# The first norm's reciprocal deviation: from a power on GpSimd to three Newton steps on VectorE

## The chip, the cores and the metric

The kernel runs on one core of a Trainium2 chip. The metric is the device time of one execution in microseconds. Before the change it is 922.28 us, the median of three runs (920.81 to 924.07).

## The reference

One transformer layer on x of 8 batches, 512 tokens and 128 channels, in float32: an attention of the delta-rule kind with a norm, and a mixture of experts (64 experts of 88 hidden units, 8 chosen for each token, 2 shared) with a norm.

```python
x = layernorm(x + attn(x, Wq, Wk, Wv, Wb, conv_q, conv_k, conv_v, g, Wo))   # the first norm
x = layernorm(x + ffn(x, gate_w, gate_bias, Wg, Wu, Wd, Sg, Su, Sd))        # the last norm

def layernorm(x):
    m, v = mean(x, -1), var(x, -1)
    return (x - m) / sqrt(v + 1e-5)

def ffn(x):
    rw = route(x @ gate_w.T)                  # sigmoid, 4 of 8 groups, top 8, normalised weights
    routed = sum over e of rw[:, e] * mlp(x, Wg[e], Wu[e], Wd[e])
    return routed + mlp(x, Sg, Su, Sd)
```

## The kernel before

The program has three parts. In the first part each of the eight batches (four tiles of 128 tokens) goes through projection, convolution, attention, first norm and router; the normed rows are then scattered to rows_dram, sorted by expert. In the second part 72 groups of four tiles go through the experts, and their results are scattered to y_dram. In the third part the eight results of a token are summed and normed.

The order of the first part is written out by hand. AT gives each operation a place in a batch's time, CYCLE = 145 shifts one batch against the next, and `walk` sorts the operations of all batches by these places and issues them on each engine in that order. So a batch's norm and router stand in an engine's queue among the attention of the next batch. Every engine takes its queue strictly in order; semaphores connect the engines.

The operations around the change, in the order of their places:

- wo (310): TensorE adds the attention's output projection to the residual in bank bb (line 1132).
- mom (314): VectorE's `moments`: four bn_stats from PSUM (line 607), four bn_aggr (line 611) into mean_var, then var_eps = variance + 1e-5 (line 614), which raises ve_done.
- rstd (315): GpSimd's `inverse_std`: rstd = var_eps ** -0.5 (line 380), 128 x 4 numbers. GpSimd's queue is a sorted list of its own: the 32 scatters of each batch (line 389) at the places of SPREAD, and the eight powers at 315. Sixteen scatters of the batch before stand ahead of a power and sixteen behind it.
- cpt1 of the batch after (171, that is 316 on this batch's count): VectorE's masked copy into inv_t (line 676).
- shift (319): VectorE's `shifted`: -mean * rstd (line 618), after a wait for rstd_done; raises nmr_done.
- vb of the batch after (180): beta times v (line 647); then masked copies (lines 672, 676), dot products (line 656).
- x1 (323): ScalarE norms the four tiles, x * rstd + shift, into rows (line 487), after a wait for nmr_done; raises x1_done.
- x1t (324): TensorE transposes the four normed tiles (line 1042 into bank ba); x1t_c, logits and tanh follow, and then the router r0 to r8 and key0 to key2 on VectorE (lines 775 to 879), which end in the slots and weights that the scatters need (at_done, meta_done).

z2 is TensorE's product (line 1037 into fb) that stands behind x1t in its queue, for the inverse of the batch after. The attention's own norm over a head (rms, rnewt0 to rnewt2, on) already has its inverse root by VectorE: `seed` makes half of x and the first guess by a shift and a subtraction on the bits, and `newton` is one step of three instructions, each with a wait for the one before. Part three uses `moments`, `inverse_std` and `shifted` as well, on pairs of tiles.

In the last batch no attention follows. There the shared experts' work of earlier batches (SHARED, `shared`) is sorted in between; its sum into rows is line 917.

Of the kernel before, what the change touches and what calls it, by code (L numbers as in the profile page):

```python
# [9 lines left out]
ALU = mybir.AluOpType  # L10
# [4 lines left out]
P = 128  # L15
# [4 lines left out]
NT = L // P  # L20
# [65 lines left out]
          o=287, osq=289, rms=292, rnewt0=293, rnewt1=294, rnewt2=296, on=301, to=305, to_c=307, res=295, wo=310,  # L86
          mom=314, rstd=315, shift=319, x1=323, x1t=324, x1t_c=331, logits=334, tanh=342, sc=367, r0=343, r1=344, r2=350,
          r3=352, r4=353, r5=357, r6=362, r7=368, rank=370, r8=377, key0=379, key1=382, key2=385)
# [13 lines left out]
def block_program(nc, x_tok, x_chan, Wq, Wk, Wv, Wb, conv_q, conv_k, conv_v, g_rms, Wo, gate_wT, gate_bias,  # L102
                  experts, shared_guT, shared_downT, consts, masks, places, out):
    with ExitStack() as ctx:
        def sb(name, shape, dt=F32):
            return ctx.enter_context(nc.sbuf_tensor(name, shape, dt))
# [34 lines left out]
        def by_tile(ap):  # L141
# [58 lines left out]
        mean_var = [sb(f"mean_var{n}", [P, NT, 2]) for n in range(2)]  # L200
        var_eps, rstd, shift = ([sb(f"{m}{n}", [P, NT]) for n in range(2)] for m in ("var_eps", "rstd", "shift"))
        group_sum, group_rank, group_on = sb("group_sum", [P, 32]), sb("group_rank", [P, 32]), sb("group_on", [P, 32], I32)
        top8 = sb("top8", [P, NT, 8])
# [14 lines left out]
            sx_done sd_mm ksd_done osd_done y_done tr_mm u_done o_done osq_done t_done orms_done orr_done on_done  # L218
            ont_mm ont_done res_mm wo_mm st_done mv_done ve_done rstd_done nmr_done x1_done x1t_mm x1t_done
            logit_mm route_step tanh_done score_done  # L220
            pick_done e24_done w_done ws_done wi_done rw_done ka_done ta_done rank_mm ranked_done
# [4 lines left out]
            xq_in0 xq_in1 xq_in2 xq_in3 xt_mm xt_done gu_mm sil_done hid_done own_done both_done at_w_done go_done  # L226
            ht_mm ht_done ye_mm ye_done half_zero ys0 ys1 ys2 ys3
# [148 lines left out]
        @block.gpsimd  # L376
        def _(pool):
            def inverse_std(b, tiles=NT):
                pool.wait_ge(S.ve_done, b + 1)
                pool.tensor_tensor(rstd[b % 2][:, 0:tiles], var_eps[b % 2][:, 0:tiles], minus_half[:, 0:tiles],  # L380
                                   ALU.pow).then_inc(S.rstd_done, 1)

            def scatter(a, n):
                i, k = n // TOPK, n % TOPK
                if n == 0:
                    pool.wait_ge(S.x1_done, a + 1)
                    pool.wait_ge(S.at_done, a + 1)
                    pool.wait_ge(S.meta_done, a + 1)
                pool.indirect_dma_start(rows_dram, bass.IndirectOffsetOnAxis(ap=slot_of(a)[:, i, k:k + 1], axis=0),  # L389
                                        rows[:, NT * a + i, :], None).then_inc(scat[a], 16)  # L390

            pool.memset(minus_half[:, :], -0.5)
            pool.memset(half[:, :], 0.5).then_inc(S.half_set, 1)
            pool.wait_ge(S.places_in, 16)
            pool.wait_ge(S.half_set, 1)
            for _, a, n in sorted([(a * CYCLE + AT["rstd"], a, -1) for a in range(B)]
                                  + [(a * CYCLE + at, a, n) for a in range(B) for n, at in enumerate(SPREAD)]):
                if n < 0:
                    inverse_std(a)
                else:  # L400
                    scatter(a, n)

            for q in range(QUADS):
                pool.wait_ge(S.go_done, q + 1)
                pool.wait_ge(S.ye_done, q + 1)
                for i in range(4):
                    t = 4 * q + i
                    pool.indirect_dma_start(y_dram, bass.IndirectOffsetOnAxis(ap=go_to[:, t:t + 1], axis=0),  # L408
                                            y_sb[q % YRING][:, i, :], None, bounds_check=B * L * PLACES - 1,
                                            oob_is_err=False).then_inc(ys[q % YRING], 16)  # L410
            for u in range(PAIRS):
                if u >= 2:
                    pool.wait_ge(S.ln2_done, u - 1)
                inverse_std(B + u, 2)

# [171 lines left out]
        def _(dve):  # L587
# [16 lines left out]
            def moments(b, r, tiles=NT):  # L604
                n = b % 2
                for i in range(tiles):
                    ins = dve.bn_stats(stats[:, i, :], r[:, i, :])
                ins.then_inc(S.st_done, 1)
                dve.wait_ge(S.st_done, b + 1)
                for i in range(tiles):  # L610
                    ins = dve.bn_aggr(mean_var[n][:, i, :], stats[:, i, :])
                ins.then_inc(S.mv_done, 1)
                dve.wait_ge(S.mv_done, b + 1)
                dve.tensor_scalar(var_eps[n][:, 0:tiles], mean_var[n][:, 0:tiles, 1], LN_EPS, None, ALU.add).then_inc(S.ve_done, 1)  # L614

            def shifted(b, tiles=NT):
                dve.wait_ge(S.rstd_done, b + 1)
                dve.scalar_tensor_tensor(out=shift[b % 2][:, 0:tiles], in0=mean_var[b % 2][:, 0:tiles, 0], scalar=-1.0,
                                         in1=rstd[b % 2][:, 0:tiles], op0=ALU.mult, op1=ALU.mult).then_inc(S.nmr_done, 1)

            def steps(a, op):
# [128 lines left out]
                if op == "shift":  # L750
                    if a >= 2:
                        dve.wait_ge(S.x1_done, a - 1)
                    shifted(a)
                router(a, op)

            def router(b, op):
# [73 lines left out]
                if op == "r8":  # L830
# [8 lines left out]
                    dve.tensor_reduce(weight_sum[:, :], by_token(tour1), AX.X, ALU.add).then_inc(S.ws_done, 1)  # L839
                    dve.wait_ge(S.ws_done, 2 * b + 1)  # L840
                    dve.tensor_scalar(weight_sum[:, :], weight_sum[:, :], 1e-20, None, ALU.add).then_inc(S.ws_done, 1)
                    dve.wait_ge(S.ws_done, 2 * b + 2)
                    dve.reciprocal(weight_inv[:, :], weight_sum[:, :]).then_inc(S.wi_done, 1)
                    dve.wait_ge(S.wi_done, b + 1)
                    dve.scalar_tensor_tensor(out=by_token(rw), in0=by_token(tour1), scalar=ROUTED_SCALE,
# [17 lines left out]
                if op == "key1":  # L863
                    dve.wait_ge(S.kb2_done, b + 1)
                    for i in range(NT):
                        ins = dve.max(top_b[:, i * TOPK:(i + 1) * TOPK], key_b[:, i * E:(i + 1) * E])
                    ins.then_inc(S.tb_done, 1)
                    dve.wait_ge(S.ka_done, b + 1)
                    for i in range(NT):
                        ins = dve.max(top_a[:, i * TOPK:(i + 1) * TOPK], key_a[:, i * E:(i + 1) * E])  # L870
                    ins.then_inc(S.ta_done, 1)
                if op == "key2":
                    dve.wait_ge(S.tb_done, b + 1)
# [3 lines left out]
                    dve.wait_ge(S.ta_done, b + 1)  # L877
                    dve.wait_ge(S.low_done, b + 1)
# [97 lines left out]
            for n in range(QUADS + 4):  # L976
# [11 lines left out]
                if n < QUADS:  # L988
# [3 lines left out]
                    dve.tensor_tensor(own[m], row[:, :, C_S:C_S + TOPK].bitcast(U32),  # L992
                                      row_id[:, tiles_of(q)].unsqueeze(2).broadcast_to([P, 4, TOPK]), ALU.is_equal).then_inc(S.own_done, 1)
                    dve.wait_ge(S.own_done, q + 1)
# [4 lines left out]
                    dve.wait_ge(S.at_w_done, q + 1)  # L999
                    dve.tensor_scalar(go_to[:, 4 * q:4 * q + 4], w_at[q % 4][:, :, 1], float(NOWHERE), None, ALU.add).then_inc(S.go_done, 1)  # L1000
# [14 lines left out]
            for n in range(PAIRS + 2):  # L1015
# [11 lines left out]
                if 0 <= n - 2 < PAIRS:  # L1027
                    u = n - 2
                    if u >= 2:
                        dve.wait_ge(S.ln2_done, u - 1)  # L1030
                    shifted(B + u, 2)

# [329 lines left out]
```

## Time and profile before

| what | us |
|---|---|
| median of three runs | 922.28 |
| the profiled execution | 918.53 |
| its span, first to last instruction | 916.7 |
| TensorE busy (matmul) | 718.8 |
| VectorE busy | 533.0 |
| GpSimd busy | 561.5 |
| ScalarE busy | 257.9 |
| granted TensorE clock, mean of the span | 0.905 |

The profile gives one execution. Busy time counts instructions at work, not waits. Times in the rows are microseconds from the span's start, and an instruction's idle time stands in brackets with what ended it. Starts on an engine can lie ahead of the end of the instruction before, since instructions are pipelined. PE is TensorE, DVE is VectorE, ACT is ScalarE, POOL is GpSimd.

### The profile page before, as it was taken

The page shows a single profiled execution, that of the slowest core. Times are in us where ns is not written, and L with a number is a line of the kernel's source. Part 1 is how long each engine was busy: PE and PEld are TensorE (multiplying, and loading weights), DVE is VectorE, ACT ScalarE, POOL GpSimd, SP SyncE. Part 2 cuts the span into 40 slices and gives each one's busy share as a digit, 9 for nine tenths or more (in the row PEclk, how much of TensorE's full clock was granted, in tenths as well). Part 3 has the DMA queues.
Part 4 walks back from the last instruction along what each step waited for, and adds up shares of the span by engine and source line. Part 5 has one row for each costly group of instructions (what it writes and reads, how often), then busy time and mean ns, then how long its engine had stood idle before and what let it go on. Part 6 is the DMA issues. An engine that isn't in the chain of part 4 may idle for free.

```text
span 916.7 us, 16566 instructions
## 1 busy us (share of the span) xinstructions
PE 718.8 (78%) x4598; PEld 613.2 (67%) x4598; DVE 533.0 (58%) x1902; ACT 257.9 (28%) x627; POOL 561.5 (61%) x574
## 2 busy tenths in 40 slices
PE   3789898989898977776789788879878788772485
PEld 2577686867676856443469687779878777762475
DVE  2357978798888887563248545444444444430374
ACT  1233232323232322120225323233232323220022
POOL 0000277777777776777606777777777777777322
PEclk9899998999898989697899999998999999995699
DMA  7203041414142331114335444444443444311794
GB/s 183 79 2 92 18 146 62 147 59 149 61 148 83 114 104 59 58 55 129 90 84 154 124 124 114 106 108 104 107 114 104 117 115 104 91 33 32 280 406 151
DMA packets 96602, 101.05 MB, mean 110 GB/s; under 512 B 22312, under 2 KB 80414, under 8 KB 96515
## 3 DMA queue, kind: packets, MB, share of 16 engines
q1 hardware_dynamic: 72035, 61.56, 23.9%
q0 software_dynamic: 21504, 36.75, 12.0%
q10 hardware_dynamic: 2976, 1.69, 0.7%
q8 instruction: 41, 0.67, 0.3%
q14 instruction: 46, 0.38, 0.1%
HBM read 56.14 MB, written 45.88 MB: 111 GB/s over the span
## 4 chain that ended last, share of the span: by engine, by line
PE 26%; issue 21%; DVE 20%; POOL 20%; DMA 7%; ACT 3%; ACTq 2%; POOLq 1%; DVEq 0%; SPq 0%
POOL y_dram L408 20%; DMA out<-arena 3%; PE fc L1037 3%; PE fa L1037 2%; PE pa L1062 2%; PE pb L1062 2%; DMA y_dram<-arena 2%; PE fb L1037 2%; PE ba L1042 2%; DVE arena L672 2%; PE bb L1037 1%; PE bb L1196 1%; DVE arena L676 1%; PE fb L1186 1%; PE pb L1180 1%
## 5 line engine op out<-in xcount | busy, mean ns | idle before, releaser
L408 POOL DMA_INDIRECT y_dram<-arena x288 | 282.0, 979 | 116.1 <-issue 84.7
L389 POOL DMA_INDIRECT rows_dram<-rows x256 | 256.0, 1000 | 98.4 <-issue 77.5
L1244 PE MATMUL bb<-weights,arena 88*128 x768 | 107.8, 291 | 62.8 <-ACT arena L557 61.8
L1244 PEld LDWEIGHTS bb<-weights,arena 88*128 88x128 f32 x768 | 95.6, 199 | 75.7 <-issue 75.3
L557 ACT ACTIVATE arena<-bb 128x512 f32<-128x512 f32 x72 | 43.0, 597 | 227.9 <-DMA y_dram<-arena 225.9
L380 POOL TENSOR_TENSOR rstd<-var_eps,minus_half 128x2 f32<-128x2 f32 (+1 forms) x24 | 23.2, 967 | 133.0 <-DVE var_eps L614 109.8
L983 DVE COPY arena<-ba 88x512 f32<-88x512 f32 x48 | 32.8, 684 | 58.2 <-PE ba L1254 50.6
L1037 PE MATMUL fb<-arena 128*128 128x128 f32 x384 | 52.8, 280 | 12.3 <-DVE arena L672 12.0
L1037 PEld LDWEIGHTS fb<-arena 128*128 128x128 f32 x384 | 47.2, 191 | 22.0 <-issue 11.3
L1062 PE MATMUL pa<-tap,xc 128*128 128x384 f32 (+1 forms) x128 | 48.1, 500 | 14.5 <-DMA g_col<-g_rms 14.5
L1037 PEld LDWEIGHTS fc<-arena 128*128 128x128 f32 x384 | 50.2, 198 | 9.8 <-issue 2.0
L1037 PE MATMUL fc<-arena 128*128 128x128 f32 x384 | 53.8, 285 | 1.9 <-ACT arena L469 1.4
L469 ACT ACTIVATE arena<-fb 128x512 f32<-128x512 f32 x40 | 23.9, 597 | 100.0 <-PE fb L1037 100.0
L1062 PE MATMUL pb<-tap,xc 128*128 128x384 f32 (+1 forms) x128 | 47.4, 495 | 0.0
L1254 PE MATMUL ba<-const,arena 128*88 128x128 f32 x288 | 46.5, 287 | 0.0
L1037 PE MATMUL fa<-arena 128*128 128x128 f32 x320 | 45.5, 288 | 0.8 <-ACT arena L458 0.8
L1007 DVE SCALAR_TENSOR_TENSOR arena<-fb,arena 128x88 f32<-128x88 f32 x72 | 18.9, 305 | 45.6 <-ACT arena L564 44.6
L672 DVE COPY_PREDICATED arena<-mask,fc 128x512 f32<-128x512 uint32 x40 | 29.1, 728 | 25.8 <-PE fc L1037 25.8
L1007 DVE SCALAR_TENSOR_TENSOR arena<-pa,arena 128x88 f32<-128x88 f32 x72 | 18.9, 305 | 41.6 <-ACT arena L564 40.6
L1037 PEld LDWEIGHTS fa<-arena 128*128 128x128 f32 x320 | 42.3, 206 | 1.2 <-ACT arena L451 1.2
L1062 PEld LDWEIGHTS pa<-tap,xc 128*128 128x128 f32 x128 | 23.3, 197 | 27.1 <-issue 18.0
L1267 PE MATMUL fb<-weights,arena 128*128 x192 | 40.7, 353 | 0.3 <-ACT arena L571 0.3
(259 smaller groups left out, 1472.0 us busy)
## 6 DMA issues: line engine op xcount, KB each, us to landing
arena<-y_dram SPq DMA_DIRECT2D x16, 1024.0 KB, 8.7
arena<-rows_dram SPq DMA_DIRECT2D x192, 76.0 KB
weights<-experts SPq DMA_DIRECT2D x16, 608.0 KB
arena<-rows_dram SPq DMA_DIRECT2D x192, 38.0 KB
y_dram<-arena POOLq DMA_INDIRECT x288
rows_dram<-rows POOLq DMA_INDIRECT x256, 2.4
rows_dram<-zero SPq DMA_DIRECT2D x8, 304.0 KB, 7.0
xc<-x_chan SPq DMA_DIRECT2D x8, 256.0 KB, 4.1
```

Of the source, the lines that this page charges most:

```text
L389: pool.indirect_dma_start(rows_dram, bass.IndirectOffsetOnAxis(ap=slot_of(a)[:, i, k:k + 1], axis=0), rows[:, NT * a + i, :], None).then_i ...
L408: pool.indirect_dma_start(y_dram, bass.IndirectOffsetOnAxis(ap=go_to[:, t:t + 1], axis=0), y_sb[q % YRING][:, i, :], None, bounds_check=B ...
L469: act.activation(z_sb, fb[:, :], ACT.Copy).then_inc(S.z_done, 1)
L557: act.activation(y_sb[q % YRING], by_tile(bb[:, :]), ACT.Copy).then_inc(S.ye_done, 1)
L672: dve.copy_predicated(by_tile(inv), mask_of(k, 0), by_tile(fc[:, :])).then_inc(S.inv_done, 1)
L983: dve.tensor_copy(hid_t[q % 2][0:I, :], ba[0:I, :]).then_inc(S.ht_done, 1)
L1007: ins = dve.scalar_tensor_tensor(out=hid[q % 2][:, i, :], in0=gate_up(q, i // 2)[:, i % 2, 1, :], scalar=w_at[q % 4][:, i, 0:1], in1=sil[q ...
L1037: mm = pe.matmul(blk(ps, i), lhs(i), rhs(i), start=True, stop=True)
L1062: mm = pe.matmul(ps[:, 0:m], xc[n][:, at:at + P], tap[:, k, 0:m], start=(k == KS - 1), stop=(k == 0))
L1244: mm = pe.matmul(blk(bb, i), blk(lhs, i)[0:I, :], weights[0:I, bass.ds(at[q][h][i] + 2 * I, D)], start=(h == 0), stop=(h == halves(q) - 1))
L1254: mm = pe.transpose(ba[0:I, i * P:(i + 1) * P], hid[q % 2][:, i, :], ident)
L1267: mm = pe.matmul(ps, blk(lhs, i), weights[:, bass.ds(at[q][h][i], 2 * I)], start=(h == 0), stop=(h == halves(q) - 1))
```

## The change

In the first part GpSimd has the scatters alone. At the place of shift, VectorE itself computes the inverse root of var_eps: `seed`, three times `newton`, a multiplication by -1 into rstd (since `newton` leaves the negative), and shift as mean times the negative root. The place rstd is dropped from AT. `inverse_std` remains for part three, where VectorE's wait for rstd_done is written at the call. Three new small buffers are added, and several semaphores are merged with others, with their counts changed to fit.

```diff
-          mom=314, rstd=315, shift=319, x1=323, x1t=324, x1t_c=331, logits=334, tanh=342, sc=367, r0=343, r1=344, r2=350,
+          mom=314, shift=319, x1=323, x1t=324, x1t_c=331, logits=334, tanh=342, sc=367, r0=343, r1=344, r2=350,
...
+        half_var, step_var, neg_rstd = sb("half_var", [P, NT]), sb("step_var", [P, NT]), sb("neg_rstd", [P, NT])
...
-            def inverse_std(b, tiles=NT):
-                pool.wait_ge(S.ve_done, b + 1)
+            def inverse_std(b, tiles):
+                pool.wait_ge(S.ve_done, B + b + 1)
                 pool.tensor_tensor(rstd[b % 2][:, 0:tiles], var_eps[b % 2][:, 0:tiles], minus_half[:, 0:tiles],
                                    ALU.pow).then_inc(S.rstd_done, 1)
...
             pool.wait_ge(S.half_set, 1)
-            for _, a, n in sorted([(a * CYCLE + AT["rstd"], a, -1) for a in range(B)]
-                                  + [(a * CYCLE + at, a, n) for a in range(B) for n, at in enumerate(SPREAD)]):
-                if n < 0:
-                    inverse_std(a)
-                else:
-                    scatter(a, n)
+            for _, a, n in sorted((a * CYCLE + at, a, n) for a in range(B) for n, at in enumerate(SPREAD)):
+                scatter(a, n)
...
-                inverse_std(B + u, 2)
+                inverse_std(u, 2)
...
-                dve.wait_ge(S.st_done, b + 1)
+                dve.wait_ge(S.st_done, 2 * b + 1)
                 for i in range(tiles):
                     ins = dve.bn_aggr(mean_var[n][:, i, :], stats[:, i, :])
-                ins.then_inc(S.mv_done, 1)
-                dve.wait_ge(S.mv_done, b + 1)
+                ins.then_inc(S.st_done, 1)
+                dve.wait_ge(S.st_done, 2 * b + 2)
                 dve.tensor_scalar(var_eps[n][:, 0:tiles], mean_var[n][:, 0:tiles, 1], LN_EPS, None, ALU.add).then_inc(S.ve_done, 1)
-            def shifted(b, tiles=NT):
-                dve.wait_ge(S.rstd_done, b + 1)
+            def shifted(b, tiles):
                 dve.scalar_tensor_tensor(out=shift[b % 2][:, 0:tiles], in0=mean_var[b % 2][:, 0:tiles, 0], scalar=-1.0,
                                          in1=rstd[b % 2][:, 0:tiles], op0=ALU.mult, op1=ALU.mult).then_inc(S.nmr_done, 1)
...
                 if op == "shift":
                     if a >= 2:
                         dve.wait_ge(S.x1_done, a - 1)
-                    shifted(a)
+
+                    dve.wait_ge(S.ve_done, a + 1)
+                    seed(var_eps[n][:, :], half_var[:, :], neg_rstd[:, :], S.lnr_done, 11 * a)
+                    for m in range(3):
+                        newton(half_var[:, :], neg_rstd[:, :], step_var[:, :], S.lnr_done, 11 * a + 2 + 3 * m)
+                    dve.wait_ge(S.lnr_done, 11 * (a + 1))
+                    dve.tensor_scalar(rstd[n][:, :], neg_rstd[:, :], -1.0, None, ALU.mult)
+                    dve.scalar_tensor_tensor(out=shift[n][:, :], in0=mean_var[n][:, :, 0], scalar=1.0,
+                                             in1=neg_rstd[:, :], op0=ALU.mult, op1=ALU.mult).then_inc(S.nmr_done, 1)
                 router(a, op)
...
+                    dve.wait_ge(S.rstd_done, u + 1)
                     shifted(B + u, 2)
```

## Rows read from the trace of the kernel before

**Rows 1.** The page, part 4: the chain that ended last, shares by engine.

```profile
PE 26%; issue 21%; DVE 20%; POOL 20%; DMA 7%; ACT 3%; ACTq 2%; POOLq 1%; DVEq 0%; SPq 0%
```

**Rows 2.** Timeline of DVE, batch 3: start, duration, line, out<-in, idle before.

```profile
214.64 0.41 DVE L614 TENSOR_SCALAR var_eps<-mean_var 128x4 f32<-128x4 f32 x1
214.72 0.73 DVE L676 COPY_PREDICATED arena<-mask,fa 128x512 f32<-128x512 uint32 x1
216.27 0.16 DVE L618 SCALAR_TENSOR_TENSOR shift<-mean_var,rstd 128x4 f32<-128x4 f32 x1 [0.82 <-POOL rstd L380]
...
222.75 0.73 DVE L672 COPY_PREDICATED arena<-mask,fc 128x512 f32<-128x512 uint32 x1 [0.34 <-PE fc L1037]
```

**Rows 3.** Timeline of POOL, the power of batch 3.

```profile
215.13 1.04 POOL L380 TENSOR_TENSOR rstd<-var_eps,minus_half 128x4 f32<-128x4 f32 x1
```

**Rows 4.** Timeline of ACT, the four activations x1 of batch 3.

```profile
216.47 1.50 ACT L487 ACTIVATE rows<-bb,shift,rstd 128x128 f32<-128x128 f32 x4 [0.79 <-issue]
```

**Rows 5.** Timeline of PE, x1t of batch 3 and the product z2 behind it.

```profile
218.03 0.66 PE L1042 MATMUL ba<-const,rows 128*128 128x128 f32 x4
218.52 1.06 PE L1037 MATMUL fb<-arena 128*128 128x128 f32 x8
```

**Rows 6.** Windows: stretch, its length, busy time by engine, granted clock, DMA.

```profile
210.50:222.70 12.20, 12.12 (x90) 10.76 (x91) 8.50 (x31) 5.82 (x15) 9.62 (x10) 1.00 0.53 187
222.70:241.00 18.30, 15.40 (x99) 11.93 (x97) 17.39 (x67) 4.21 (x11) 13.95 (x14) 0.98 0.18 61
```

**Rows 7.** Timeline of DVE, inverse root of the attention's norm, batches 3 and 1.

```profile
207.33 0.17 DVE L590 TENSOR_SCALAR half_rms<-rms_ss 128x16 f32<-128x16 f32 x1
...
207.62 0.21 DVE L593 TENSOR_SCALAR rms_r<-rms_r 128x16 uint32<-128x16 uint32 x1
207.86 0.18 DVE L598 TENSOR_TENSOR step_rms<-rms_r 128x16 f32<-128x16 f32 x1
...
209.75 0.69 DVE L744 SCALAR_TENSOR_TENSOR arena<-arena,rms_r 128x512 f32<-128x512 f32 x1
...
120.35 0.41 DVE L590 TENSOR_SCALAR half_rms<-rms_ss 128x16 f32<-128x16 f32 x1
...
122.91 0.69 DVE L744 SCALAR_TENSOR_TENSOR arena<-arena,rms_r 128x512 f32<-128x512 f32 x1
```

**Rows 8.** Waits, first part: who waited for whom, total us, times, longest.

```profile
POOL rstd L380 <- DVE var_eps L614: 91.1, 6, 83.6
DVE shift L618 <- POOL rstd L380: 5.1, 8, 0.9
PE fa L1108 <- DVE arena L686: 11.4, 7, 2.3
```

**Rows 9.** Timeline of DVE and PE, batch 1: the masked copy, x1t.

```profile
127.87 0.73 DVE L676 COPY_PREDICATED arena<-mask,fa 128x512 f32<-128x512 uint32 x1
...
131.12 0.60 PE L1042 MATMUL ba<-const,rows 128*128 128x128 f32 x4
```

**Rows 10.** Timeline, batches 6 and 7: copy or sum on DVE, x1t on PE.

```profile
347.85 0.73 DVE L676 COPY_PREDICATED arena<-mask,fa 128x512 f32<-128x512 uint32 x1
351.28 0.66 PE L1042 MATMUL ba<-const,rows 128*128 128x128 f32 x4 [0.36 <-ACT rows L487]
...
393.04 0.69 DVE L917 TENSOR_TENSOR rows<-rows,fc 128x512 f32<-128x512 f32 x1 [0.28 <-PE fc L1196]
397.63 0.60 PE L1042 MATMUL ba<-const,rows 128*128 128x128 f32 x4
```

**Rows 11.** Timeline: last batch's weights on DVE, POOL's first scatter of part two.

```profile
413.26 0.19 DVE L879 SCALAR_TENSOR_TENSOR rows<-top_a,low_b 128x32 uint32<-128x32 uint32 x1
...
483.39 1.00 POOL L408 DMA_INDIRECT y_dram<-arena  x1 [28.64 <-ACT arena L557]
```

**Rows 12.** PE's timeline, then a window (columns as in rows 6), batch 6.

```profile
342.10 0.66 PE L1042 MATMUL ba<-const,arena 128*128 128x128 f32 x4 [2.83 <-DVE arena L744]
...
344.00:346.00 2.00, 2.00 (x12) 2.00 (x11) 0.73 (x1) 0.00 (x0) 1.25 (x2) 0.50 0.28 84
```

More of the change, by code:

```diff
@@ L218, in block_program @@
             sx_done sd_mm ksd_done osd_done y_done tr_mm u_done o_done osq_done t_done orms_done orr_done on_done
[L219 removed]
+            ont_mm ont_done res_mm wo_mm st_done ve_done lnr_done rstd_done nmr_done x1_done x1t_mm x1t_done
             logit_mm route_step tanh_done score_done
[L221 removed]
+            pick_done e24_done w_done ws_done rw_done ka_done rank_mm ranked_done
             carry_done kb2_done tb_done low_done meta_done at_done scat04 scat15 scat26 scat3 scat7
@@ L225, in block_program @@
             row_done wcol_done id_done zero_pad
-            xq_in0 xq_in1 xq_in2 xq_in3 xt_mm xt_done gu_mm sil_done hid_done own_done both_done at_w_done go_done
+            xq_in0 xq_in1 xq_in2 xq_in3 xt_mm xt_done gu_mm sil_done hid_done both_done at_w_done go_done
             ht_mm ht_done ye_mm ye_done half_zero ys0 ys1 ys2 ys3
@@ L839, in router @@
                     dve.tensor_reduce(weight_sum[:, :], by_token(tour1), AX.X, ALU.add).then_inc(S.ws_done, 1)
-                    dve.wait_ge(S.ws_done, 2 * b + 1)
+                    dve.wait_ge(S.ws_done, 3 * b + 1)
                     dve.tensor_scalar(weight_sum[:, :], weight_sum[:, :], 1e-20, None, ALU.add).then_inc(S.ws_done, 1)
-                    dve.wait_ge(S.ws_done, 2 * b + 2)
-                    dve.reciprocal(weight_inv[:, :], weight_sum[:, :]).then_inc(S.wi_done, 1)
-                    dve.wait_ge(S.wi_done, b + 1)
+                    dve.wait_ge(S.ws_done, 3 * b + 2)
+                    dve.reciprocal(weight_inv[:, :], weight_sum[:, :]).then_inc(S.ws_done, 1)
+                    dve.wait_ge(S.ws_done, 3 * b + 3)
                     dve.scalar_tensor_tensor(out=by_token(rw), in0=by_token(tour1), scalar=ROUTED_SCALE,
@@ L870, in router @@
                         ins = dve.max(top_a[:, i * TOPK:(i + 1) * TOPK], key_a[:, i * E:(i + 1) * E])
-                    ins.then_inc(S.ta_done, 1)
+                    ins.then_inc(S.tb_done, 1)
                 if op == "key2":
-                    dve.wait_ge(S.tb_done, b + 1)
+                    dve.wait_ge(S.tb_done, 2 * b + 1)
                     dve.tensor_scalar(slot_of(b), top_b[:, :].rearrange("p (i k) -> p i k", k=TOPK).bitcast(U32), 11, None,
@@ L876, in router @@
                     dve.tensor_scalar(low_b[:, :], top_b[:, :].bitcast(U32), 255, None, ALU.bitwise_and).then_inc(S.low_done, 1)
-                    dve.wait_ge(S.ta_done, b + 1)
+                    dve.wait_ge(S.tb_done, 2 * b + 2)
                     dve.wait_ge(S.low_done, b + 1)
@@ L992, in _ @@
                     dve.tensor_tensor(own[m], row[:, :, C_S:C_S + TOPK].bitcast(U32),
-                                      row_id[:, tiles_of(q)].unsqueeze(2).broadcast_to([P, 4, TOPK]), ALU.is_equal).then_inc(S.own_done, 1)
-                    dve.wait_ge(S.own_done, q + 1)
+                                      row_id[:, tiles_of(q)].unsqueeze(2).broadcast_to([P, 4, TOPK]), ALU.is_equal).then_inc(S.at_w_done, 1)
+                    dve.wait_ge(S.at_w_done, 2 * q + 1)
                     dve.tensor_tensor(both[m], row[:, :, C_W:C_S].rearrange("p i (s k) -> p i s k", s=2),
@@ L998, in _ @@
                     dve.tensor_reduce(w_at[q % 4], both[m], AX.X, ALU.add).then_inc(S.at_w_done, 1)
-                    dve.wait_ge(S.at_w_done, q + 1)
+                    dve.wait_ge(S.at_w_done, 2 * q + 2)
                     dve.tensor_scalar(go_to[:, 4 * q:4 * q + 4], w_at[q % 4][:, :, 1], float(NOWHERE), None, ALU.add).then_inc(S.go_done, 1)
```

## Prediction

> **What bounds the kernel now.** I read the page first. The chain that ended last is shared out among TensorE, VectorE and GpSimd with no engine on top [rows 1], so an average decides nothing. The change lies in the first part, where eight batches (0 to 7) go through one hand-written order, one batch about every 43.4 us ((214.72 - 127.87) / 2) [rows 2, 9]. So I read one batch there, batch 3, on each engine in order of time.
>
> VectorE computes var_eps, does one masked copy for the next batch (its start 0.08 us after that of var_eps), then stands for 0.82 us until GpSimd's power is done, and multiplies out shift [rows 2]. GpSimd starts the power 0.08 us after var_eps has ended (214.64 + 0.41 = 215.05, then 215.13) and needs 1.04 us [rows 3]. ScalarE starts x1 0.04 us after shift has ended (216.43, then 216.47) and is done at 217.97 [rows 4]. TensorE's transposes of x1 (x1t) begin at 218.03 with no idle time noted, and the next product (z2) at 218.52 [rows 5]. From 210.5 to 222.7 us TensorE is busy 12.12 of 12.20 us; from there to 241 us VectorE is busy 17.39 of 18.30 us, and it begins that stretch with a masked copy that has waited 0.34 us for TensorE [rows 2, 6]. So the chain of a batch is: TensorE full, then VectorE full. x1t stands inside TensorE's full stretch, 0.06 us behind the end of x1. Whatever makes shift later makes TensorE wait, and VectorE's full stretch starts later by the same time.
>
> GpSimd does not set the pace. In six of the eight batches its power waits for var_eps; VectorE in turn waits 5.1 us for the power over all eight [rows 8].
>
> **What is removed.** GpSimd loses eight powers of 1.04 us. Who gains? The last batch's slots and weights are written at 413.26 + 0.19 = 413.45 us; the last scatter ends at 483.39 - 28.64 = 454.75 us, and then GpSimd has nothing for 28.64 us, until the second part's first results come from ScalarE [rows 11]. The 41.3 us between are 32 scatters. At the page's mean of 0.98 to 1.0 us and the issue time between two they fill it, so removing powers ahead of them brings the end forward by some 1 us at most, and nothing waits for it within those 28.64 us. I cost it at nothing; the cover is the shared expert's work on TensorE and ScalarE, and with that cover gone the gain would be the 1 us. VectorE loses its wait for GpSimd; that is in the sum below, which compares ends of shift.
>
> **What is added.** Per batch, between the masked copy and shift on VectorE: half, the shifted bits, the subtraction, nine Newton instructions and a multiplication by -1. No row has these on 128x4, but the first twelve run on 128x16 in the attention's norm: from the first to the start of what follows, 209.75 - 207.33 = 2.42 us in one batch and 122.91 - 120.35 = 2.56 us in another [rows 7]. Nine Newton instructions are 209.75 - 207.86 = 1.89 us of it, 0.21 us from start to start, where one takes 0.18 us: nearly all of it is fixed cost and the wait for the one before, so four columns for sixteen save little, and I take 2.42 us. Shift doesn't depend on the multiplication by -1 and starts 0.08 us behind it (as the masked copy behind var_eps); it takes 0.16 us [rows 2]. So shift ends 2.42 + 0.08 + 0.16 = 2.66 us after the first added instruction starts. From below the bound is 14 starts with no waits between, 14 x 0.08 = 1.1 us; from above the other batch's 2.8 us. The rows with the same chain of waits are the nearest: I keep 2.4 to 2.8 us for the range.
>
> **Batch 3.** The masked copy ends at 215.45, and an instruction with nothing to wait for starts a little ahead of that; I take 215.37. Shift would end at 218.03 instead of 216.43, x1 start at 218.07 and end at 219.57, x1t start at 219.63 instead of 218.03. TensorE stands 1.60 us in its full stretch. z2 needs beyond x1t only the next masked copy on VectorE, which comes behind shift and the product beta times v: started at about 217.95 and 218.6, done at 219.3, still ahead of x1t. The dot products and the rest of what is queued there come after that and end before the copy that waits for TensorE. So 1.60 us lie on the chain, TensorE is what is late next, and batch 4 has the same pattern.
>
> **The other batches.** Batch 1 stands for 0, 1, 2 and 5, where var_eps took 0.17 us and x1 had a bit more margin: copy from 127.87, first added instruction at 127.87 + 0.65, shift ended 2.66 us later at 131.18, x1 at 132.72, x1t from 132.78 instead of 131.12 [rows 9]: 1.66 us. Batch 6, where x1t waits for x1 already: 347.85 + 0.65 + 2.66 + 0.04 + 1.50 + 0.06 = 352.76 instead of 351.28: 1.48 us. Batch 7 has no masked copy there, but a sum for the shared expert from 393.04: 393.04 + 0.61 + 2.66 + 1.60 = 397.91 instead of 397.63, 0.28 us, since x1 had waited for ScalarE before [rows 10].
>
> **Sum.** 4 x 1.66 + 2 x 1.60 + 1.48 + 0.28 = 11.6 us. Merged semaphores, the second part and the last norm keep their instructions and order: 0. The profiled execution took 918.53 us, so it would be 930.1; the median of the runs shown lies 3.75 us above it, and the forecast for that is 922.28 + 11.6 = 933.9 us.
>
> **Rivals.** (a) Faster: the wait for GpSimd goes and the new instructions fit in its place. That decides at 14 instructions in 0.82 us, a start every 0.06 us. Then the 5.1 us of waiting go [rows 8]: 917 us. The dependent starts of 0.21 us speak against it [rows 7]. The Trainium skill, VectorE: DVE Perf Modes, section on the TRN2 errata, has 58 cycles and one per element at 0.96 GHz for an instruction from SBUF; an estimate from that page is 0.065 us for four columns and 0.9 us for all 14, which is about this rival's case. The same instructions at 0.17 us each and 0.21 from start to start disagree with it.
>
> (b) No change: TensorE makes up its 1.6 us while VectorE is the full one. For it: TensorE is busy 15.40 of 18.30 us in that stretch [rows 6]. Against it: that stretch begins with a copy that waits for TensorE's product behind x1t [rows 2]. 922 to 924 us.
>
> (c) Contention: scatters and VectorE's small instructions hold each other up. var_eps took 0.41 instead of 0.17 us beside a scatter [rows 2], half in the norm 0.41 us in one batch and 0.17 in another [rows 7]. The new chain has four of that kind (half, bits, subtraction, times -1): 4 x 0.24 x 8 = 7.7 us more, 941.6 us. As the two batches differ by 0.14 us over all twelve, I hold it for unlikely. The Trainium skill, SBUF — State Buffer, section Who interferes with whom, says that a tensor_scalar can take the port pair that VectorE shares with GpSimd and that the later of two is shut out until the other ends; the 0.41 us agree with that.
>
> (d) Clock: the hole in TensorE's full stretch drops its granted clock. TensorE idled for 2.83 us ahead of 342.10, and from 344 to 346 us the clock was 0.50, 1.2 of 2.4 GHz [rows 12]; eight products then take about twice their time, and 1.5 to 3 us are lost. In batches 0 to 6 that would be 10 to 20 us: 944 to 954 us. Against it: TensorE waits for the decay's sums 11.4 us in seven batches, 1.6 us each [rows 8], and full clock around such a hole is the rule in these stretches (0.98 from 222.7 to 241) [rows 6]. In one or two batches it would cost 2 to 5 us, which the range takes in.
>
> **How the numbers follow.** Forecast, 929 to 940 us: 0.70. Contention (c): 0.09. Clock (d): 0.08. Partly hidden, 925 to 929: 0.05, which also holds the case that the wait moves to another place and the change doesn't lengthen what it seems to. No change (b): 0.05. Faster (a): 0.03. The range from 926 to 944 us takes in the 2.4 and 2.8 us ends (-0.26 and +0.14 in seven batches), the spread of the runs of before (920.81 to 924.07), (c), and the mild form of (d). A measurement of this kernel can tell 0.3%, 2.8 us, from no change: faster 0.03, within 0.05, slower 0.92.
>
> **What the profile would show.** Right: VectorE's 14 instructions take 2.5 to 2.8 us a batch; x1t has about 1.6 us of idle time ahead of it in batches 0 to 5, put down to x1; GpSimd waits at the first scatter of a batch for slots and weights; batches are 45.0 us apart; the second part starts 11 to 12 us later. Wrong: x1t without idle time (b), the chain in under 1.5 us (a), 0.4 us for most instructions of one input (c), granted clock 0.5 behind x1t (d).

## The result, and the profile after

The changed kernel takes 932.82 us (median of 9 runs, 929.49 to 933.55); the kernel before, on the same chip, 922.48 us (10 runs). The ratio is 1.0102, interval 1.008 to 1.0124, about 9.4 us more. The profiled execution took 931.62 us with a span of 929.8 us, against 918.53 and 916.7. The mean granted clock of the span is 0.897 of full speed, against 0.905.

The page, parts 4 and 1: shares of the last chain (as [rows 1]), then busy time, share of the span and instructions of each engine.

```profile
PE 24%; DVE 23%; issue 22%; POOL 19%; DMA 6%; ACT 3%; ACTq 1%; POOLq 1%; DVEq 0%; SPq 0%
...
PE 720.5 (77%) x4598; PEld 616.4 (66%) x4598; DVE 547.4 (59%) x2006; ACT 259.2 (28%) x627; POOL 554.0 (60%) x566
```

GpSimd lost 7.5 us of busy time and VectorE gained 14.4; the shares alone don't say that the time rose. For that one reads a batch.

Timeline of VectorE in the kernel after, batch 3: start, duration, line, out<-in, idle before. These rows answer to [rows 2].

```profile
220.53 0.17 DVE L611 TENSOR_SCALAR var_eps<-mean_var 128x4 f32<-128x4 f32 x1
220.61 0.73 DVE L672 COPY_PREDICATED arena<-mask,fa 128x512 f32<-128x512 uint32 x1
221.24 0.15 DVE L587 TENSOR_SCALAR half_var<-var_eps 128x4 f32<-128x4 f32 x1
221.30 0.16 DVE L588 TENSOR_SCALAR neg_rstd<-var_eps 128x4 uint32<-128x4 uint32 x1
221.50 0.17 DVE L590 TENSOR_SCALAR neg_rstd<-neg_rstd 128x4 uint32<-128x4 uint32 x1
221.70 0.16 DVE L595 TENSOR_TENSOR step_var<-neg_rstd 128x4 f32<-128x4 f32 x1
221.90 0.16 DVE L597 TENSOR_TENSOR step_var<-step_var,half_var 128x4 f32<-128x4 f32 x1
...
223.47 0.40 DVE L755 TENSOR_SCALAR rstd<-neg_rstd 128x4 f32<-128x4 f32 x1
223.55 0.32 DVE L756 SCALAR_TENSOR_TENSOR shift<-mean_var,neg_rstd 128x4 f32<-128x4 f32 x1
...
228.38 0.42 DVE L779 SCALAR_TENSOR_TENSOR arena<-arena,bias_b 128x256 f32<-128x256 f32 x1 [0.86 <-ACT arena L496]
```

The new chain stands behind the masked copy, each Newton instruction starting some 0.2 us behind the one it depends on and itself 0.16 us long. From the copy's start to the end of shift it is 223.87 - 220.61 = 3.26 us; before it was 216.43 - 214.72 = 1.71 us, the wait for GpSimd included.

The last of these rows is the router's first instruction, with which VectorE's full stretch begins; it waits for tanh on ScalarE, which comes behind x1, x1t and the logits. The same instruction in the kernel before, batch 3:

```profile
220.93 0.42 DVE L775 SCALAR_TENSOR_TENSOR arena<-arena,bias_b 128x256 f32<-128x256 f32 x1 [0.65 <-ACT arena L499]
```

From the start of var_eps to this instruction it was 220.93 - 214.64 = 6.29 us [rows 2] and is 228.38 - 220.53 = 7.85 us now. Over the eight batches these differences add up to 11.0 us (1.40 to 1.68 us in batches 0 to 6, 0.14 us in batch 7). From the router's first instruction to the next batch's var_eps, the seven stretches together take 264.8 us before and 264.6 us after. So in this pair of executions practically all of the first part's lateness arises between var_eps and the router.

Timeline of TensorE in the kernel after, x1t of batches 1, 3 and 6, and what follows it in batch 3 (as [rows 5]).

```profile
134.14 0.65 PE L1047 MATMUL ba<-const,rows 128*128 128x128 f32 x4 [1.45 <-ACT rows L484]
...
225.47 0.66 PE L1047 MATMUL ba<-const,rows 128*128 128x128 f32 x4 [1.45 <-ACT rows L484]
225.97 1.06 PE L1042 MATMUL fb<-arena 128*128 128x128 f32 x8
226.86 1.06 PE L1147 MATMUL br<-router_w,arena 128*128 128x64 f32 x8
...
363.43 0.66 PE L1047 MATMUL ba<-const,rows 128*128 128x128 f32 x4 [1.76 <-ACT rows L484]
```

Where TensorE had no idle time, it now has 1.45 us. Over batches 0 to 6 the holes add up to 10.07 us; less the 0.36 us that batch 6 had before [rows 10], 9.7 us. That is a little less than the router's lateness.

Waits of the kernel after in the first part: who waited for whom, total us, times, longest.

```profile
POOL rows_dram L390 <- DVE rows L883: 130.8, 7, 107.2
ACT rows L484 <- DVE shift L756: 16.2, 8, 2.3
PE ba L1047 <- ACT rows L484: 10.1, 7, 1.8
```

GpSimd, with no power in its queue, waits for slots and weights ahead of a batch's first scatter: 107.2 us for the first batch and 130.8 - 107.2 = 23.6 us in the six waits after it. The second part's first scatter on GpSimd tells how much later everything is there; it answers to [rows 11].

```profile
495.15 1.00 POOL L405 DMA_INDIRECT y_dram<-arena  x1 [29.66 <-ACT arena L554]
```

It starts 495.15 - 483.39 = 11.76 us later in this pair of executions. GpSimd had then been idle since 465.49 us, for 29.66 us instead of 28.64.

### The profile page after: what moved, and what is told of

It reads as the page before. It is cut to its first block, busy times and chain, and to the rows that moved or that the text cites. A ratio compares the mean times of both kernels' runs of the same rounds, so it can differ in the third digit from the quotient of the medians.

```text
span 929.8 us, 16662 instructions
## 1 busy us (share of the span) xinstructions
PE 720.5 (77%) x4598; PEld 616.4 (66%) x4598; DVE 547.4 (59%) x2006; ACT 259.2 (28%) x627; POOL 554.0 (60%) x566
## 4 chain that ended last, share of the span: by engine, by line
PE 24%; DVE 23%; issue 22%; POOL 19%; DMA 6%; ACT 3%; ACTq 1%; POOLq 1%; DVEq 0%; SPq 0%
POOL y_dram L405 19%; DMA out<-arena 3%; PE fc L1042 2%; PE ba L1047 2%; PE pb L1067 2%; DMA y_dram<-arena 2%; DVE arena L668 2%; PE fb L1042 2%; PE fa L1113 1%; DVE arena L672 1%; PE bb L1042 1%; PE pa L1067 1%; PE bb L1201 1%; PE fa L1042 1%; DMA g_col<-g_rms 1%
## 5 line engine op out<-in xcount | busy, mean ns | idle before, releaser
L1249 PE MATMUL bb<-weights,arena 88*128 x768 | 110.1, 295 | 62.3 <-ACT arena L554 59.9
L1249 PEld LDWEIGHTS bb<-weights,arena 88*128 88x128 f32 x768 | 97.9, 203 | 74.2 <-issue 74.0
L1042 PE MATMUL fb<-arena 128*128 128x128 f32 x384 | 53.1, 281 | 11.7 <-DVE arena L668 11.4
L668 DVE COPY_PREDICATED arena<-mask,fc 128x512 f32<-128x512 uint32 x40 | 29.0, 726 | 23.6 <-PE fc L1042 23.6
L381 POOL TENSOR_TENSOR rstd<-var_eps,minus_half 128x2 f32<-128x2 f32 x16 | 14.8, 927 | 41.8 <-ACT arena L579 22.9
L1272 PE MATMUL pa<-weights,arena 128*128 x192 | 39.6, 345 | 0.0
```

Of the source, the lines that this page charges most:

```text
L668: dve.copy_predicated(by_tile(inv), mask_of(k, 0), by_tile(fc[:, :])).then_inc(S.inv_done, 1)
L1042: mm = pe.matmul(blk(ps, i), lhs(i), rhs(i), start=True, stop=True)
L1249: mm = pe.matmul(blk(bb, i), blk(lhs, i)[0:I, :], weights[0:I, bass.ds(at[q][h][i] + 2 * I, D)], start=(h == 0), stop=(h == halves(q) - 1))
L1272: mm = pe.matmul(ps, blk(lhs, i), weights[:, bass.ds(at[q][h][i], 2 * I)], start=(h == 0), stop=(h == halves(q) - 1))
```

## The experiments

Each ratio below is to the kernel before, in runs on the same chip.

**merge: the change without its main part.** The merged semaphores stay; the power goes back to GpSimd and shift to its old form.

```diff
+            for _, a, n in sorted([(a * CYCLE + 315, a, -1) for a in range(B)]
+                                  + [(a * CYCLE + at, a, n) for a in range(B) for n, at in enumerate(SPREAD)]):
+                if n < 0:
+                    inverse_std(a - B, NT)
...
-                    seed(var_eps[n][:, :], half_var[:, :], neg_rstd[:, :], S.lnr_done, 11 * a)
-                    for m in range(3):
-                        newton(half_var[:, :], neg_rstd[:, :], step_var[:, :], S.lnr_done, 11 * a + 2 + 3 * m)
...
+                    shifted(a, NT)
```

> The kernel after with the power put back on GpSimd in its old place, so that only the merged semaphores are left of the change. Theory (the later shift alone makes the time): no change against before, 922.5 us, within 1.5 us. Rival (the merged semaphores or their other counts make VectorE wait somewhere): 925 us or more, with new waits in the rows of the router or of the second part.

Measured: 920.71 us, ratio 0.9995 (0.997 to 1.0019), as the theory had it. The merged semaphores cost nothing that these runs can tell (from 3 us less to 2 us more by the interval), so the difference lies in what merge takes back: the chain on VectorE in place of GpSimd's power.

**n1 and n5: one Newton step, and five.** With one step the root is less exact. The counts of lnr_done, 11 for a batch, become 5 and 17.

```diff
-                    for m in range(3):
+                    for m in range(1):     # n5: range(5)
```

> The kernel after with one Newton step in place of three (the root is less exact by that): six instructions fewer of the chain, some 0.195 us from start to start each in the trace of after, 1.17 us a batch. Theory: the idle time ahead of x1t (1.29 to 1.45 us after the change) shrinks to 0.1 to 0.3 us, and seven batches give back 8.2 us: 924.6 us. Rival (the price is contention of VectorE's single-input instructions with the scatters, of which Newton steps have none): stays near 930 us or above.

> The kernel after with five Newton steps: six instructions more, 1.17 us a batch. Theory: idle time ahead of x1t near 2.6 us, 8.2 us more in seven batches: 941.0 us. Rival (clock): a hole that long in TensorE's full stretch drops the granted clock to 0.5 behind it, 1.5 to 3 us more a batch: 951 to 962 us.

Measured for n1: 925.46 us, ratio 1.0031 (1.001 to 1.0052), within 1 us of what the theory gave. In the waits of its first part TensorE's for x1 are nearly gone:

```profile
PE ba L1047 <- ACT rows L484: 0.8, 2, 0.7
```

From var_eps to the router's first instruction it is 6.49 us in five of the seven batches of n1, between the 6.16 to 6.29 us of batches 0 to 5 before and their 7.68 to 7.85 us in the kernel after: the time follows this stretch.

Measured for n5: 951.81 us, ratio 1.0299 (1.0255 to 1.0342). Two steps more are six instructions of 0.195 us; in seven batches 8.2 us. The ratio rose by 0.0197 from that of the change, 18.2 us (the intervals leave some 4 us either way). Most of the rest is seen behind x1t. Timeline of TensorE in n5, batch 3:

```profile
235.33 1.12 PE L1047 MATMUL ba<-const,rows 128*128 128x128 f32 x4 [2.54 <-ACT rows L484]
236.24 1.92 PE L1042 MATMUL fb<-arena 128*128 128x128 f32 x8
237.95 1.40 PE L1147 MATMUL br<-router_w,arena 128*128 128x64 f32 x8
```

The window of n5 behind that hole (columns as in [rows 6]):

```profile
236.00:238.00 2.00, 2.00 (x12) 2.00 (x11) 1.07 (x7) 0.90 (x2) 1.39 (x3) 0.50 0.20 52
```

The hole is 2.54 us here (2.46 to 2.88 over the batches), and the stretch behind it ran at a granted clock of 0.50, the lower level, 1.2 of 2.4 GHz. From the start of x1t to the end of br (the router's product) it is 237.95 + 1.40 - 235.33 = 4.02 us instead of 226.86 + 1.06 - 225.47 = 2.45 us above: 1.57 us more. VectorE's first instruction of the router comes 4.25 to 4.47 us behind x1t in batches 0 to 5, where it was 2.90 us in the kernel after, and 2.90 us in batch 6, where the clock stayed at 1.00. These six add up to 8.8 us; with the 8.2 us of the instructions that is 17 of the 18.2 us. In the kernel after, the same stretch behind a hole of 1.45 us ran at full clock, as it did in its other batches:

```profile
226.00:228.00 2.00, 2.00 (x19) 2.00 (x18) 1.05 (x7) 1.53 (x4) 1.40 (x2) 1.00 0.17 48
```

So the clock rival named a real cost, and n5 came out at the low end of the 951 to 962 us that it gave; the change itself, with its shorter holes, does not pay it behind x1t. The length of one hole alone does not tell, though. In the kernel before, TensorE's hole of 1.52 us ahead of the products for the decay's sums is followed by the lower clock, as holes of 1.50 to 1.53 us are in the other batches, with a second hole of 1.20 us or more between. Timeline of TensorE and the window behind:

```profile
238.78 2.20 PE L1108 MATMUL fa<-const,arena 128*128 128x2 f32 x16 [1.52 <-DVE arena L686]
242.19 1.12 PE L1042 MATMUL ba<-const,arena 128*128 128x128 f32 x4 [1.20 <-ACT arena L474]
242.00:244.00 2.00, 1.79 (x7) 1.39 (x8) 1.90 (x4) 0.13 (x1) 1.70 (x2) 0.50 0.11 39
```

**early: the chain one place ahead of the masked copy.**

```diff
-          mom=314, shift=319,
+          mom=314, shift=315,
```

> The kernel after with shift and its Newton steps at place 315, ahead of the masked copy of the batch after (316): the same instructions, 0.63 us earlier. Theory (x1's lateness makes the time): 0.63 us less in seven batches, 4.4 us: 928.4 us. Rival (VectorE's load in that stretch makes it, wherever shift stands in it): 932.8 us as after, since nothing is taken away and the masked copy is 2.4 us later.

Measured: 937.24 us, ratio 1.016 (1.0117 to 1.0203). Both expectations were missed: neither had counted that TensorE also waits for the masked copy. TensorE's and VectorE's timelines of this kernel, batch 3:

```profile
228.26 1.13 PE L1042 MATMUL fc<-arena 128*128 128x128 f32 x8 [1.92 <-DVE arena L672]
230.12 0.60 PE L1047 MATMUL ba<-const,rows 128*128 128x128 f32 x4
```

```profile
227.33 0.15 DVE L756 SCALAR_TENSOR_TENSOR shift<-mean_var,neg_rstd 128x4 f32<-128x4 f32 x1
227.40 0.72 DVE L672 COPY_PREDICATED arena<-mask,fa 128x512 f32<-128x512 uint32 x1
```

x1t has no idle time any more, but the product into fc, which stands ahead of it, waits 1.92 us for the masked copy that the chain has pushed back. The hole moved forward in TensorE's queue and grew from 1.45 to 1.92 us. From var_eps to the router's first instruction it is now 8.17 to 8.56 us, and 10.06 us in batch 1, where the granted clock fell to 0.53 from 136 to 138 us (behind a hole of 2.08 us; behind one of 2.15 us in batch 2 it stayed at 1.00).

**pooldummy: is GpSimd's relief worth anything?** The kernel after, with eight powers on GpSimd at their old place whose results nobody reads. VectorE waits ahead of mom for the power of two batches before, since that reads the var_eps which mom overwrites.

```diff
+                if n < 0:
+                    pool.wait_ge(S.ve_done, a + 1)
+                    pool.tensor_tensor(spare[:, NT * a:NT * (a + 1)], var_eps[a % 2][:, :], minus_half[:, :], ALU.pow).then_inc(S.rstd_done, 1)
...
+                    if a >= 2:
+                        dve.wait_ge(S.rstd_done, a - 1)
                     moments(a, by_tile(bb[:, :]))
...
```

> The kernel after, and GpSimd does its eight powers again in their old place among the scatters, into a buffer that nobody reads. Theory (taking the powers off GpSimd gives nothing): 932.8 us, within 1.5 us; the last scatter ends at most 2 us later and well ahead of the second part. Rival (GpSimd's relief gave back a part that the new chain then lost): 936 us or more.

Measured: 930.01 us, ratio 1.0086 (1.0058 to 1.0114), an interval that overlaps that of the change. The second part's first scatter:

```profile
496.42 1.00 POOL L410 DMA_INDIRECT y_dram<-arena  x1 [30.29 <-ACT arena L559]
```

The last scatter of rows ended at 496.42 - 30.29 = 466.13 us, 0.64 us later than without the powers, and 30 us of idle time follow either way. Putting the powers back costs nothing that can be measured, so the relief is worth nothing here, as the prediction had costed it.

**extra_full and extra_pause: what do twelve such instructions cost, by their place?** merge plus half, bits, subtraction and nine Newton instructions whose results are not used: once behind key2, in VectorE's full stretch, once ahead of the sum u, for which VectorE waits.

```diff
-          ... key0=379, key1=382, key2=385)
+          ... key0=379, key1=382, key2=385, extra=386)     # extra_pause: extra=429.5
...
+                if op == "extra":
+                    if a >= 1:
+                        dve.wait_ge(S.lnr_done, 11 * a)
+                    seed(var_eps[n][:, :], half_var[:, :], neg_rstd[:, :], S.lnr_done, 11 * a)
+                    for m in range(3):
+                        newton(half_var[:, :], neg_rstd[:, :], step_var[:, :], S.lnr_done, 11 * a + 2 + 3 * m)
```

> The kernel with the power on GpSimd and merged semaphores, plus twelve instructions of the new chain (seed and three Newton steps, their result unused) behind key2, in the stretch where VectorE is full. Theory (where VectorE is full its own time counts in full): 12 x 0.195 = 2.35 us in seven to eight batches, 16 to 19 us: 939 to 941 us. Rival (only TensorE's full stretch counts, VectorE's load elsewhere has slack): 922 to 925 us.

> As the run with the twelve extra instructions behind key2, but these stand ahead of u, where VectorE waits 1 to 1.7 us a batch for TensorE (11.0 us in seven batches before). Theory: the pause takes up some 1.5 us of 2.35 and the rest counts: about 6 us, 928 to 929 us. Rival (VectorE's load counts wherever it stands): 939 to 941 us.

Measured: extra_full 941.39 us, ratio 1.0208 (1.0153 to 1.0263), some 19 us; extra_pause 925.43 us, ratio 1.0037 (1.001 to 1.0064), some 3.4 us. The wait that makes the difference, in the first part of extra_full:

```profile
DVE arena L719 <- PE bb L1044: 10.8, 7, 1.7
```

In extra_pause the sum follows the last added instruction with no idle time:

```profile
205.93 0.16 DVE L603 SCALAR_TENSOR_TENSOR neg_rstd<-step_var,neg_rstd 128x4 f32<-128x4 f32 x1
206.01 0.69 DVE L719 SCALAR_TENSOR_TENSOR arena<-bb,arena 128x512 f32<-128x512 f32 x1
```

The pause ahead of the sum is 10.8 / 7 = 1.5 us a batch and took up most of the chain's 2.35 us: extra_full came out where the theory put it, extra_pause some 3 us below, which stays open. So the same twelve instructions, added, cost 19 or 3 us by the stretch in which they stand. The change, which also removes VectorE's wait for GpSimd, lies between with its 9 us.

**fill: is TensorE's hole itself the price?** In the kernel after, x1t moves behind the product into fb (z3) that stood behind it, and vb moves behind the masked copy for which this product waits, so that TensorE has other work while x1 is late. The logits move too, behind four products of the convolution (pb).

```diff
-          vb=180, ... x1t=324, x1t_c=331, logits=334
+          vb=182, ... x1t=331, x1t_c=332, logits=339
```

> The kernel after with other places: x1t at 331 with x1t_c at 332 (behind the product of the batch after that stood behind it), logits at 339, vb at 182 (behind the masked copy that this product waits for). TensorE then has that product to do while x1 is late. Theory 1 (TensorE's hole itself is the price): the hole shrinks from 1.45 to about 0.45 us, 7 us less: 926 us. Theory 2 (the price is x1's lateness on the way x1, x1t, logits, tanh, r0, since VectorE's full stretch begins with r0 and only 0.34 us are lost behind it): at most 0.34 us a batch, 930 to 933 us.

Measured: 935.27 us, ratio 1.0137 (1.008 to 1.0193). TensorE's timeline, batch 3, and below it VectorE's first instruction of the router:

```profile
224.59 1.13 PE L1042 MATMUL fb<-arena 128*128 128x128 f32 x8 [0.54 <-DVE arena L668]
225.55 0.60 PE L1047 MATMUL ba<-const,rows 128*128 128x128 f32 x4
225.99 1.46 PE L1067 MATMUL pb<-tap,xc 128*128 128x384 f32 x4
227.28 1.00 PE L1147 MATMUL br<-router_w,arena 128*128 128x64 f32 x8
```

```profile
228.73 0.43 DVE L779 SCALAR_TENSOR_TENSOR arena<-arena,bias_b 128x256 f32<-128x256 f32 x1 [1.19 <-ACT arena L496]
```

The hole at x1t is gone and the time is not, which speaks for the theory that the price is the lateness of x1 and not TensorE's idle time. The router's first instruction starts at 228.73 us, where it started at 228.38 us in the kernel after: it waits for x1, x1t, the logits and tanh, and VectorE's full stretch begins with it. The late x1 is paid on that way as well, so filling TensorE's hole brought nothing.

The run is no clean test of the size: the logits' product came 0.42 us later behind the four products of the convolution (227.28 for 226.86 us), and the masked copy behind the router's start no longer waits its 0.34 us for TensorE. In batch 7 the logits' product now stands behind one of the shared experts, and the router started 10.35 us behind var_eps instead of 8.02 us. That is about what the run lies above the second theory's 930 to 933 us, which the interval takes in as well.

**k1 to k4: work moved into the pause.** If VectorE's full stretch sets the period, moving its key instructions to the pause should shorten it. k1 (from merge) and k2 (from the kernel after) move key1 and key2, k3 and k4 likewise key0 too.

```diff
-          ... key0=379, key1=382, key2=385)
+          ... key0=379, key1=429.2, key2=429.4)      # k1, k2
+          ... key0=429.1, key1=456.2, key2=456.4)    # k3, k4
```

> The power on GpSimd (merged semaphores), and key1 and key2 of a batch, 1.5 us of VectorE's full stretch, stand ahead of u of the next batch, where VectorE waits 1 to 1.7 us for TensorE. Theory 1 (VectorE's full stretch is the bound that binds): 1.5 us in seven batches, 10.5 us less than the kernel before: 911 to 914 us. Theory 2 (GpSimd's queue binds as soon as VectorE is relieved: 32 scatters of 1.01 us with 0.305 us of issue between are 42.1 us a batch, the power 1.24 us, against 43.4 us a batch): the power is late behind its scatters and the time stays within 2 us of before, 919 to 922 us, with VectorE's wait for the power grown from 5 to about 15 us.

> The kernel after with the same two places: 1.5 us less in VectorE's full stretch, and GpSimd with scatters alone. Both theories: 932.8 - 10.5 = 922.3 us, as the batches (45.0 us apart after the change) come down to 43.5 us, still above the 42.1 us of the scatters. Rival (the keys hold up u and its successors for more than the pause): 926 us or more.

> As k1, and key0 too is moved: key0 (1.15 us) ahead of u of the next batch, key1 and key2 ahead of the masked copy behind wo, where VectorE waits 1.31 us for TensorE. 2.65 us less in the full stretch. Theory 1 (VectorE binds): 18 us less than before, 904 to 907 us. Theory 2 (GpSimd's queue with the powers in it binds): within 2 us of k1, 918 to 922 us, and VectorE waits 20 us or more for the powers.

> The kernel after with the places of k3. Nothing of the norm is queued behind scatters, so GpSimd may fall behind without holding up VectorE, up to the 29.7 us that it has left ahead of the second part. Both theories: 2.65 us less in seven batches, 932.8 - 18.5 = 914.3 us, below the kernel before. Rival (GpSimd's scatters bind here too): 42.1 us a batch and a later second part, 920 us or more.

Measured: k1 995.44 us, ratio 1.0826 (1.0791 to 1.0862); k2 933.36, 1.0144 (1.011 to 1.0178); k3 1052.8, 1.1436 (1.139 to 1.1481); k4 943.34, 1.0255 (1.0223 to 1.0288). k1 and k3 came out far above both theories. k2 and k4 missed theirs too and lie in the open ranges that their rivals left. In k1 it is a queue. Its timeline of GpSimd, the first and the last of 16 scatters and then the power, and its waits from 30 to 520 us:

```profile
225.95 0.95 POOL L390 DMA_INDIRECT rows_dram<-rows  x1 [13.00 <-DVE rows L880]
...
245.06 0.96 POOL L390 DMA_INDIRECT rows_dram<-rows  x1 [0.30 <-issue]
246.05 1.04 POOL L381 TENSOR_TENSOR rstd<-var_eps,minus_half 128x4 f32<-128x4 f32 x1
```

```profile
DVE shift L619 <- POOL rstd L381: 66.1, 8, 9.8
```

Later keys make a batch's scatters late, the power of the next batch stands behind 16 of them, and VectorE waits for the power: 66.1 us in k1, 5.1 us in the kernel before [rows 8]. In k2, with no power in that queue, this is gone, and k2 is 62 us faster than k1. Part of the 62 us is clock: behind TensorE's hole of 8.84 us ahead of x1t in k1 its granted clock was 0.50 (140 to 144 us). In k3 that hole grows to 18.39 us. So taking the power off GpSimd's queue can be worth a lot; at the places of the kernel before it is worth nothing, since the power hardly waits there.

In k2 and k4 the batches did become faster, by less than the work moved. From the router's start to the next var_eps the seven stretches take 258.7 us in k2 and 258.4 us in k4 against 264.6 us in the kernel after: 5.9 and 6.3 us less, where the expectations had 10.5 and 18.5. So VectorE's full stretch is not the only thing that sets the period; what else does was not looked for. The gain is given back at the end of the first part. Rows of k2: x1t of batch 7 on TensorE, then on VectorE a sum of the shared experts and the last weights.

```profile
403.23 0.66 PE L1047 MATMUL ba<-const,rows 128*128 128x128 f32 x4
...
429.93 0.69 DVE L921 TENSOR_TENSOR rows<-rows,fc 128x512 f32<-128x512 f32 x1 [11.30 <-DMA rows_dram<-rows]
...
431.90 0.19 DVE L883 SCALAR_TENSOR_TENSOR rows<-top_a,low_b 128x32 uint32<-128x32 uint32 x1
```

The same three in the kernel after:

```profile
408.60 0.66 PE L1047 MATMUL ba<-const,rows 128*128 128x128 f32 x4
...
424.23 0.19 DVE L883 SCALAR_TENSOR_TENSOR rows<-top_a,low_b 128x32 uint32<-128x32 uint32 x1
...
429.52 0.69 DVE L921 TENSOR_TENSOR rows<-rows,fc 128x512 f32<-128x512 f32 x1 [3.88 <-PE fc L1201]
```

Batch 7's x1t is 5.4 us earlier in k2, and its weights are 7.7 us later: ahead of them in VectorE's queue now stands a sum that writes over normed rows and must wait until these are scattered, 11.30 us in k2 and 18.50 us in k4. Late keys for batches 0 to 6 with the old places at the end would avoid that; it wasn't tried, and the 5.4 us (5.5 in k4) alone would not bring the change back to the time of before. No version measured here beats the kernel before.

## Why the prediction was right

Forecast 933.9 us (926 to 944), measured 932.82: the cost and where it is paid came out, while two of the arguments against rivals, (b) and (d) below, did not hold. By its steps:

- **Removed.** Forecast: nothing for GpSimd's relief. pooldummy agrees.
- **Added.** Forecast: 2.42 us for twelve instructions and the end of shift 2.66 us behind the first. Measured in batch 3: 223.47 - 221.24 = 2.23 us and 223.87 - 221.24 = 2.63 us (shift took 0.32 us there, 0.15 to 0.16 us in five of the batches). Over the eight batches it is 2.23 to 2.33 us and 2.48 to 2.63 us, on average 2.56. This term was over-sized by 0.1 us: on 128x4 the dependent instructions start 0.195 us apart, not 0.21 as on 128x16 [rows 7]. That four columns for sixteen save little held.
- **Batches.** Forecast: 1.60 to 1.66 us of hole ahead of x1t, 11.3 us over batches 0 to 6. Measured: 1.29, 1.45, 1.38, 1.45, 1.38, 1.36 and 1.76 us, together 9.7 us more than before. The router's lateness adds up to 11.0 us with batch 7, against the forecast's 11.6: the chain's 0.1 us in each batch is about the difference. The ratio gives 9.4 us, 7.4 to 11.4 by its interval, so the sum of 11.6 lies just above that interval. From x1t of batch 1 to that of batch 4 the batches are (270.31 - 134.14) / 3 = 45.4 us apart; forecast 45.0.
- **Merged semaphores** at 0: merge agrees.
- **Second part** 11 to 12 us later: 11.76 us between the two profiled executions, which lie 13.1 us apart where the medians lie 10.3 us apart. It is right for that pair, and above the 9.4 us of the ratio.
- **Rival (a), faster.** Out: it needed a start every 0.06 us. The prediction set the table of the Trainium skill, VectorE: DVE Perf Modes, section on the TRN2 errata, beside this, which gives the estimate of 0.065 us for four columns. The same section also has (N + 151) cycles at 0.96 GHz for a tensor_tensor in fp32: by estimate 0.161 us for four columns. The rows of lines 595 and 597 show 0.16 us each, which agree with the second and not with the first. From start to start it is 0.195 us.
- **Rival (b), no change.** Out, but the reason given against it was incomplete. It named TensorE's product behind x1t (called z2 there; in the list of places it is z3) as what delays the full stretch. But the router's first instruction starts that stretch, at 220.93 us in the kernel before, ahead of the copy at 222.75 us that waits for this product [rows 2]. fill takes the copy's wait away and no time comes back, since the router's first instruction, by way of logits and tanh, is as late.
- **Rival (c), contention.** Of the four instructions named, the multiplication took 0.40 us in batch 3 beside a scatter, and half 0.15, bits 0.16, subtraction 0.17. Over the eight batches only the multiplication was ever long (0.39, 0.40 and 0.31 us in three of them), which comes to some 0.6 us, not 7.7.
- **Rival (d), clock.** Out at x1t's holes of 1.3 to 1.8 us. n5 shows it there at 2.5 to 2.7 us, at the low end of the price that the rival gave: 1.35 to 1.57 us a batch, where 1.5 to 3 had been worked out. The argument against it was wrong, though: its stretch of 0.98 ends at 241 us, and behind the very hole that it names the granted clock was 0.50 from 242 to 246 us (the rows with n5). That x1t's holes would be spared was not shown beforehand, so that this term came out at nothing is in part luck.

The price of the change is read so: a chain of dependent instructions 1.55 us longer (in batch 3) than the wait that it replaces, on a way (shift, x1, x1t, logits, router) that both full engines take in turn.

## What to carry to other kernels

A wait of one engine for another is worth its length as the waits show it, here under 1 us a batch; whatever replaces it on the waiting engine must be shorter than that wait, and a chain of dependent small instructions costs its starts (0.195 us each on 128x4, 0.21 us on 128x16). Count such a chain from a row of the same chain elsewhere in the trace, and ask in which stretch of which engine it will stand: here the same twelve instructions, added, cost 3 us in one and 19 us in another. Off-loading an engine that waits for its input anyway gives nothing until something else puts a queue ahead of it; then (k1 against k2) it can be worth many times the instruction removed.

## What the runs showed that had not been expected

- The same hole in TensorE's work, 1.1 us longer in n5 than in the changed kernel, cost more by its clock (1.35 to 1.57 us a batch, in six of seven) than by its length.
- The first two Newton steps beyond one cost 6.5 us (ratio 1.0102 less 1.0031), the next two 18.2 us.
- The 16 scatters ahead of GpSimd's power turn a late key into a late norm: 13.00 us of waiting at the first scatter became up to 9.8 us at shift.
